# Standardising each group of x in two half steps, with a new layout of the steps of X over the first turns

### Which function is being tuned?

```python
def _cxin_conv(x, a, eps, W, b):
    ax = a @ x
    h = ax + (1.0 + eps[0]) * ax
    for i in range(3):
        h = relu(h @ W[i].T + b[i])
    return h
# x: 4096 x 128, adj: 4096 x 4096
xn = layernorm(x)
out1 = _cxin_conv(xn, adj, eps1, W1, b1)
out2 = _cxin_conv(x2, adj, eps2, W2, b2)
x = x + concatenate((out1, out2), axis=1) @ Wm.T + bm
x = x + top2_mixture_of_8_experts(layernorm(x))
```

### What does the change do?

The four activations that standardise a group are cut into two steps, NORM with the first two and REST with the other two, in two turns one after the other. The list of steps is laid out anew, so that ScalarE has one step of X in a turn apart from its slab's high half (turn 0 is as it was). The last step of a group moves from turn 27 to turn 31; the roots of the pairs (4, 5) and (6, 7) move from turns 12 and 20 to turns 14 and 23. A new semaphore counts the first halves, and the high half waits for both.

```diff
-SQUARE, ROOT, SCALE, NORM, HIGH, HIGH2 = range(6)
-X_STEPS = {0: [(HIGH2, 1), (ROOT, 1), (SCALE, 1)], 1: [(NORM, 1)], 2: [(HIGH, 1)],
-           3: [(SQUARE, 2)], 4: [(SQUARE, 3), (HIGH2, 2)], 5: [(ROOT, 2)], 6: [(SCALE, 2)], 7: [(NORM, 2)],
-           8: [(HIGH, 2)], 9: [(HIGH2, 3)], 10: [(NORM, 3), (SQUARE, 4)], 11: [(HIGH, 3), (SQUARE, 5)], 12: [(ROOT, 3)],
-           13: [(SCALE, 3), (HIGH2, 4)], 15: [(NORM, 4)], 16: [(HIGH, 4)], 17: [(HIGH2, 5)], 18: [(NORM, 5), (SQUARE, 6)],
-           19: [(HIGH, 5), (SQUARE, 7)], 20: [(ROOT, 4)], 21: [(SCALE, 4), (HIGH2, 6)], 22: [(NORM, 6)], 23: [(HIGH, 6)],
-           25: [(HIGH2, 7)], 26: [(NORM, 7)], 27: [(HIGH, 7)]}
+SQUARE, ROOT, SCALE, NORM, REST, HIGH, HIGH2 = range(7)
+X_STEPS = {0: [(HIGH2, 1), (ROOT, 1), (SCALE, 1)], 1: [(NORM, 1)], 2: [(REST, 1)], 3: [(HIGH, 1), (SQUARE, 2)],
+           4: [(HIGH2, 2), (SQUARE, 3)], 5: [(ROOT, 2)], 6: [(SCALE, 2)], 7: [(NORM, 2)], 8: [(REST, 2)], 9: [(HIGH, 2)],
+           10: [(HIGH2, 3), (SQUARE, 4)], 11: [(NORM, 3)], 12: [(REST, 3), (SQUARE, 5)], 13: [(HIGH, 3)], 14: [(ROOT, 3)],
+           15: [(SCALE, 3), (HIGH2, 4)], 16: [(NORM, 4)], 17: [(REST, 4)], 18: [(HIGH, 4), (SQUARE, 6)],
+           19: [(HIGH2, 5)], 20: [(NORM, 5), (SQUARE, 7)], 21: [(REST, 5)], 22: [(HIGH, 5)], 23: [(ROOT, 4)],
+           24: [(SCALE, 4), (HIGH2, 6)], 25: [(NORM, 6)], 26: [(REST, 6)], 27: [(HIGH, 6)], 28: [(HIGH2, 7)], 29: [(NORM, 7)],
+           30: [(REST, 7)], 31: [(HIGH, 7)]}
...
-                elif step == NORM:
+                elif step in (NORM, REST):
                     u = [q in g for g in GROUPS].index(True)
-                    act.wait_ge(ln_done, u + 1)
-                    for t in range(JT):
+                    if step == NORM:
+                        act.wait_ge(ln_done, u + 1)
+                    for t in range(JT // 2) if step == NORM else range(JT // 2, JT):
...
-                    last.then_inc(x_normed, 1)
+                    if step == REST:
+                        last.then_inc(x_normed, 1)
+                    else:
+                        last.then_inc(x_half, 1)
                 elif step == HIGH:
+                    act.wait_ge(x_half, q + 1)
                     act.wait_ge(x_normed, q + 1)
```

More of the change, by code:

```diff
@@ L287, in gnn_mixture @@
         xn_done, ln_step, sd_done = sem("xn_done"), sem("ln_step"), sem("sd_done")
-        ln_rstd, ln_done, x_normed = sem("ln_rstd"), sem("ln_done"), sem("x_normed")
+        ln_rstd, ln_done, x_normed, x_half = sem("ln_rstd"), sem("ln_done"), sem("x_normed"), sem("x_half")
         lnT_psum, xT_hi, xT_lo = sem("lnT_psum"), sem("xT_hi"), sem("xT_lo")
@@ L888, in _ @@
             x_step(NORM, 0)
+            x_step(REST, 0)
             x_step(HIGH, 0)
```

### What did one profiled run look like?

The page is one execution under the profiler, slowest core; times in us unless marked ns, Lnnn a source line. Parts: engine busy times, 40 slices in busy tenths (PEclk is TensorE's granted clock), DMA queues, the critical chain, the costliest instruction groups (busy, mean ns, idle before and its releaser), DMA issues.

```text
span 626.3 us, 9921 instructions
## 1 busy us (share of the span) xinstructions
PE 586.3 (94%) x2936; PEld 485.3 (77%) x2936; DVE 383.8 (61%) x1032; ACT 388.8 (62%) x753; POOL 199.5 (32%) x210
## 2 busy tenths in 40 slices
PE   8888999999999999999999999999999789999890
PEld 7565887887887888788788877878887679888770
DVE  6788766657667665765755677566455734444373
ACT  5776574665476566647556654755877657777560
POOL 3334501321400240131123016012254575555452
PEclk9999999999999999999999999999999989999996
DMA  8664654555654565565467665457667647867794
GB/s 310 228 235 150 200 171 158 180 173 178 184 177 164 159 211 167 183 179 174 152 178 218 180 189 200 153 172 226 215 201 234 199 141 239 291 227 238 220 327 152
DMA packets 46204, 124.27 MB, mean 198 GB/s; under 512 B 7152, under 2 KB 13040, under 8 KB 46160
## 3 DMA queue, kind: packets, MB, share of 16 engines
q1 hardware_dynamic: 41328, 113.84, 57.7%
q0 software_dynamic: 4544, 9.38, 4.1%
q10 hardware_dynamic: 288, 0.52, 0.2%
HBM read 106.02 MB, written 17.69 MB: 198 GB/s over the span
## 4 chain that ended last, share of the span: by engine, by line
PE 60%; DVE 13%; DMA 10%; ACT 6%; issue 6%; POOL 3%; SPq 2%; POOLq 0%; DVEq 0%; ACTq 0%
PE acc L595 8%; PE up L595 8%; PE acc L596 8%; PE acc L597 8%; PE up L596 8%; PE up L597 8%; DMA results<-tyr,xr 4%; DVE Al L903 4%; DMA wbuf<-wraw 3%; PE ty L711 3%; PE lay L596 2%; PE lay L597 2%; PE lay L595 2%; DMA xr<-slots 2%; POOL results L555 2%
## 5 line engine op out<-in xcount | busy, mean ns | idle before, releaser
L903 DVE TENSOR_TENSOR Al<-raw,Ah 128x512 fp32r<-128x512 f32 x256 | 181.7, 730 | 69.8 <-ACT Ah L757 68.4
L757 ACT ACTIVATE Ah<-raw 128x512 fp32r<-128x512 f32 x256 | 157.6, 631 | 81.6 <-PE up L597 42.1
L595 PE MATMUL up<-Ah,Xh 128*128 128x512 f32 x256 | 102.4, 400 | 6.0 <-DVE Al L903 5.1
L555 POOL DMA_INDIRECT results<-tyr,xr x78 | 81.0, 1038 | 79.0 <-DVE tyr L1155 66.0
L595 PE MATMUL acc<-Ah,Xh 128*128 128x512 f32 x256 | 102.3, 400 | 2.4 <-DVE Al L903 2.1
L547 POOL DMA_INDIRECT slots<-rowsrc,slots x64 | 67.6, 1056 | 104.6 <-DVE slots L1049 82.9
L597 PE MATMUL up<-Ah,Xl 128*128 128x512 f32 x256 | 100.0, 391 | 0.0
L597 PE MATMUL acc<-Ah,Xl 128*128 128x512 f32 x256 | 100.0, 391 | 0.0
L596 PE MATMUL acc<-Al,Xh 128*128 128x512 f32 x256 | 100.0, 390 | 0.0
L596 PE MATMUL up<-Al,Xh 128*128 128x512 f32 x256 | 99.9, 390 | 0.0
L711 PE MATMUL ty<-th,wbuf 128*128 128x256 f32 x312 | 74.4, 382 | 0.0
(11 more groups left out here) (171 smaller groups left out, 862.3 us busy)
## 6 DMA issues: line engine op xcount, KB each, us to landing
raw<-adj_l SPq DMA_DIRECT2D x127, 512.0 KB, 3.6
wbuf<-wraw SPq DMA_DIRECT2D x39, 516.0 KB, 3.9
xr<-slots SPq DMA_DIRECT2D x39, 130.0 KB, 3.0
yin<-results SPq DMA_DIRECT2D x14, 256.0 KB, 4.7
slots<-empty SPq DMA_DIRECT2D x8, 390.0 KB, 5.1
xraw<-x_rows SPq DMA_DIRECT2D x8, 256.0 KB, 4.0
x2raw<-x_rows SPq DMA_DIRECT2D x8, 256.0 KB, 4.2
xres<-x_rows SPq DMA_DIRECT2D x8, 256.0 KB, 4.5
```

The source lines that it names most:

```text
L555: pool.indirect_dma_start(out=result_rows[:, :], in_=tyr[:, i % YR, a * D:a * D + D], in_offset=None, out_offset=bass.IndirectOffsetOnAxis ...
L595: pe.matmul(ps, wh, ih, start=start, stop=False)
L757: return nc.scalar.activation(dst, src, ACT.Copy)
L903: return nc.vector.tensor_tensor(dst, src, f(hi), ALU.subtract)
```

### How fast was the old version?

| what | before |
|---|---|
| median of 3 runs | 629.73 us (627.77 to 630.77) |
| profiled execution | 628.12 us, span 626.3 us |
| TensorE matmul busy | 586.3 us (94%) |
| VectorE busy | 383.8 us (61%) |
| ScalarE busy | 388.8 us (62%) |
| GpSimd busy | 199.5 us (32%) |
| mean granted TensorE clock | 0.985 |

### What happened to the run time?

The edit saved 0.85% of the run time.

The changed kernel takes 623.25 us (median of 5 runs, 622.78 to 624.38) where the kernel before takes 629.73 us. The ratio is 0.9915, with a 95% interval of 0.9892 to 0.9937; of 629.73 us that is 5.4 us, or 4.0 to 6.8 us. It is faster by about 0.85%, close to twice the 2.9 us of the forecast, and the median lies just under the 623.6 us at which its range began.

The account below looks back on a forecast made before the run. It took block 0's first 32 turns to be bound by TensorE waiting on VectorE's low halves; 1.6 us (split), 1 us (roots) and 0.4 us (moved subtractions) made about 3 us, forecasting 626.8 us, range 623.6 to 630.2 us.

Parts of the forecast that it names:

- The 6.4 us of waits: TensorE's waiting on VectorE for the adjacency's low halves between 8 and 66 us, in block 0's opening: 4.3 and 2.1 us.
- 1.6 us for the split: Opening stretch: halving ScalarE's 1.65 us standardisation takes 0.83 us out of VectorE's wait, counted twice, early groups being hidden.
- 1 us for the later roots: Last two pairs: one to two more turns between squares and root shorten ScalarE's 3.15 us wait; 0.5 us per pair.
- 0.4 us for the moved steps: Moving GpSimd's subtractions to turns 28 to 31, where VectorE has room, gives perhaps 0.4 us.
- a cap on the gain: VectorE itself is busy 7.9 of 10 us in the opening stretch, which limits what can be saved.
- The way to the other side: High halves of X come later, GpSimd's low half misses turns 28, 32, 36; TensorE waits 1.3 us each: 633.5 us.

### Why was the prediction right in its direction and short by half?

**The main cause.** The gain comes from the places of the steps, not from the split. With the new list and the four activations in one piece the kernel took 622.37 us (ratio 0.9918, interval 0.9894 to 0.9943). The mark for the end of the opening stretch, where ScalarE starts on the high half of the matrix Wsh in turn 33, came at 62.23 us, against 62.18 us in the full change and 67.96 us before. With the split alone the kernel took 627.54 us (ratio 1.0003, interval 0.9978 to 1.0027).

**How the places pay.** VectorE, which makes the low halves that TensorE waits for, limits the opening stretch, together with GpSimd, whose subtractions hold it up. A pair of groups costs about 14 us before and after, counted from one scale chain (VectorE's small steps from the root to the scale) to the next. The new list puts 9 slabs into each such time in place of 7 and 8. With empty turns put into the old order and nothing else changed, a slab more added only 0.55 to 1.1 us to such a time, while it feeds TensorE for 1.36 us. With the new list the last scale chain ends 0.87 us earlier and three slabs further on; the rest of the gain at the mark comes in the turns behind it, of which three fewer remain.

The empty turns alone brought 1.76 us at the mark, as each pair then took 15.1 us. The new list gains 4.0 us more than they do: 1.2 us before the first of these chains, 1.3 us in the first pair, 0.8 us in the second and 0.7 us behind it. Two things are seen there in VectorE's timelines. Squares of x, which GpSimd does not hold, stand under its subtractions where low halves stood: in the first pair VectorE's rows are held for 2.7 us beyond their free length in place of 3.6 us, and ahead of the pairs a low half that took 1.37 us beside a subtraction runs in its free time. And VectorE waits less for ScalarE's high halves: 1.6 us in the second pair in place of 2.2 us, while its rows are held there for about 3.6 us in both. (Free lengths are 0.69, 1.29 and 1.89 us for one, two and three low halves in a row, and 2.49 us, an estimate by the same step, for four.) Moving only the squares, in the old turns, cut the two pairs from 14.0 us to 12.5 and 12.8 us and brought 2.7 us at the mark.

How much of the 4.0 us belongs to each move of the list is not settled: empty turns and moved squares together gave 2.8 us and not their sum, and in the list high halves of x, squares and some other steps stand a turn away from where that run had them. Up to its turn 5 the new list, with the four activations in one piece, differs from the old one only in that the high half of group 1 stands in turn 3 in place of turn 2, with the squares of group 2; the first root of a pair then came at 22.13 us in place of 23.13 us.

**What bounds the kernel was named rightly.** The prediction said that the opening turns wait on VectorE, and that what is saved there comes off the end nearly whole. The lead of 5.78 us at the end of the opening was still 5.68 us at the end of the blocks, and the ratio gives 5.4 us. The 6.4 us of waits that it added up were no measure of the gain, though: with the new places alone these waits fell only to 5.0 us, and those of the weight loads, which it did not count, from 12.1 to 5.0 us.

**The step that failed: 1.6 us for the split.** The prediction took VectorE's wait of 1.63 us for the high half that ScalarE wrote only after a standardisation of 1.65 us, and reckoned that halving the block would take 0.83 us out of it, twice. The wait did fall to 0.86 us, but behind the second half there came another, of 1.32 us with the split alone: 2.18 us for the two, against 1.98 us before. In the changed kernel the same waits come to 1.82 us. The mark at the end moved by 0.9 us with the split alone, which came from GpSimd's subtractions meeting other rows, and the time by nothing that stands out of its noise; on top of the new places the split moved the mark by 0.05 us.

**1 us for the later roots: not borne out.** ScalarE stood 3.15 us at a root, twice, and the prediction counted 0.5 us for each from one or two more turns ahead of it. With roots and scales of the pairs one turn later, and nothing else, the wait was 2.63 us and the time 628.50 us (ratio 1.0010, interval 0.9992 to 1.0028). The first root came no earlier (36.34 us, and 36.25 us before): ScalarE was ahead, as the prediction itself had said, and its wait held nothing up. This is no clean price of the term: in the last pair that run put the scale into the turn of the standardisation, and TensorE stood for 1.95 us and then ran at half its granted clock until about 62.3 us.

**0.4 us for the moved steps: this term was mis-sized.** The prediction saw only that some of GpSimd's subtractions leave for later turns, and put 0.4 us on it, 1.4 us with the later roots. The new places as a whole are worth 5.73 us at the mark. It also took VectorE, busy 7.9 of 10 us, as a cap on the gain; but a part of that busy time was VectorE held by GpSimd, and the cap moves with it. In the first pair of the kernel before, VectorE's operations were held for 1.79 + 1.04 + 0.89 = 3.7 us beyond their free length; with the new places alone it is 0.76 + 0.35 + 0.73 + 0.87 = 2.7 us, with two more slabs in it. In the second pair it is about 3.7 and 3.6 us, with one slab more.

**The way to the other side did not come.** The prediction named low halves of x that reach TensorE too late, with 1.3 us of waiting at each of three turns (on 629.73 us that is 633.6 us, where it has 633.5). After the change no wait of TensorE for GpSimd is in the list of 8 to 66 us, nor in that of 60 to 80 us; before, there was one of 1.3 us, of a weight load.

### What carries over to other kernels?

Where side work is threaded through a pipeline, look at how many turns one round of the side work spans and what one more turn costs the engine that limits; spreading the round over more turns can pay without a faster operation anywhere. Where VectorE and GpSimd work at the same time, see in both timelines which VectorE rows lie under a GpSimd operation and whether they lengthen, and put those there that do not. An engine that waits is worth shortening only if its next product is what the limiting engine waits for: test a split by itself before the gain of a layout is credited to it.

### What did the runs show of the hardware?

**Squares and subtractions beside GpSimd.** In the timelines, VectorE's low half of a slab (two inputs) grows from 0.69 us to 1.37 or 1.73 us under a subtraction of GpSimd, and even an operation on 128 x 8 numbers grows from 0.17 to 1.06 us. The statistics of x are untouched: all 32 of them take 268 to 295 ns, in the kernel before, in this view of their line (shortest, median and longest in ns):

```profile
L913 DVE BATCH_NORM_STATS2 stats<-xraw x32: 268/272/295, 3.5 to 49.0; 128x6 f32<-128x128 f32 x32
```

The Trainium skill, in "SBUF — State Buffer", section "Who interferes with whom", says that a VectorE instruction with two inputs in SBUF contends with a GpSimd instruction that reads SBUF, that whichever comes second is blocked until the first is done, and that an instruction with at most one SBUF input, outside the modes that use two ports, does not contend. The trace agrees: 1.73 us against 0.69 us for the one, 0.86 us in both places for four of the other. One operation of the changed kernel with a single tensor as input, a multiplication by a constant on 128 x 8 numbers, took 1.23 us at 46.66 us in place of 0.17 us, under a subtraction of GpSimd; whether it ran in such a mode no run here shows.

**The granted clock behind one gap.** With the roots one turn later, TensorE stood for 1.95 us up to 57.88 us, after a shorter wait of 0.66 us up to 51.51 us, and the granted clock then fell from 1.00 to one half (1.2 in place of 2.4 GHz). In the engine table of that kernel:

```profile
56.00:58.00 2.00, 0.12 (x1) 0.12 (x2) 0.69 (x1) 2.00 (x5) 0.30 (x1) 1.00 0.23 94
58.00:60.00 2.00, 2.00 (x7) 1.33 (x8) 1.82 (x2) 2.00 (x6) 1.74 (x2) 0.78 0.00 0
60.00:62.00 2.00, 2.00 (x6) 1.52 (x6) 2.00 (x3) 2.00 (x6) 0.70 (x1) 0.50 0.72 211
62.00:64.00 2.00, 2.00 (x9) 1.65 (x8) 1.20 (x2) 0.92 (x2) 1.30 (x1) 0.87 0.68 225
```

The matmuls went from 0.39 us each to 0.63 us until about 62.3 us, and that kernel's opening ended 2.07 us later than before, although its wait at the root had become shorter. In the changed kernel the longest such wait is 1.8 us, and the granted clock stays at 1.00 in every window up to 100 us.
